# Feed-forward and output stages moved into the attention rows, and the PSUM angle banks regrouped from two sets of three to three sets of two

### Which function is being tuned?

```python
def ffn(x): return tanh(x @ W1 @ W2 @ W3 + bias)
x = x + 0.5 * ffn(layernorm(x))
h = layernorm(x)
q, k, v = (split_heads(h @ W.T + b) for W, b in ((Wq, bq), (Wk, bk), (Wv, bv)))   # (B, 16, L, 8)
sim = einsum('bhid,bhjd->bhij', q, k) / sqrt(8) / (abs(temperature) + 0.1)
scores = sum(alpha[:, f] * sin(2 * pi * sim / freq[f] + phi[:, f]) for f in range(5))
w = sigmoid(scores)
w = w / (sum(w, -1) + 1e-10)
x = x + layernorm((w @ v merged over heads) @ Wo.T + bo) * gamma + beta
x = x + 0.5 * ffn(layernorm(x))
```

### What was edited?

Only two rows go through a first stage of their own. The feed-forward of row b + 2 and the output projection and feed-forward of row b - 1 are done inside attention row b: their matrix products between the angle sets (one per set, in banks 6 and 7), their VectorE steps between the additions and between the halves, their tanh after a half's sines, and their inverse square roots on GpSimd. After the last row only that row's output remains. Normalising, which ScalarE did in part, is VectorE's now. h goes to the next row through SBUF, not DRAM. The six angle banks are shared as three sets of two: 80 sine instructions of 128 x 1024 per half take the place of 52 of 128 x 1536 and 2 of 128 x 1024. In the diff, `m` counts sine slots (0 to 39 of a half), `s` counts angle sets, and `set_of(m * BLOCKS)` is the set that holds the first block of slot m.

```diff
 SINS = 6
-SETS = 2
-BANKS_SET = 3
+SETS = 3
+BANKS_SET = 2
 MAGIC = 1.5 * 2.0 ** 23
...
+            write_image(0, 0)
+            sp.wait_ge(b_cst, IMAGE_CONSTS * 16)
+            sp.wait_ge(s_ones, 5)
+            load_pair(0, 0)
+            load_pair(0, 1)
+            write_image(0, 1)
...
+            first_transposes(0, 2, 1)
+            spread_tables()
+            first_transposes(1, 4, 1)
+            first_feed_forward(0, 3)
+            first_feed_forward(1, 0)
+            first_transposes(0, 2, 2)
+            first_transposes(1, 4, 2)
+            pe.wait_ge(f_c[0], 2)
+            pe.wait_ge(s_tables, 1)
+            for part in range(2):
+                project(BK_B, 1, part, hT, b_kps)
+            for part in range(2):
+                project(BK_A, 0, part, hT, b_qps)
+            for t in range(TC):
+                values(V_FIRST, 0, t)
 
 
...
+            X_T_FROM, X_FF_FROM, V1_FROM, OUT_FROM = (set_of(m * BLOCKS) for m in (5, 13, 18, 29))
+            X1_T_FROM, X2_T_FROM, V0_FROM = (set_of(m * BLOCKS) for m in (4, 9, 13))
+            X2_FF_FROM, KEYS_FROM, QUERIES_FROM = (set_of(m * BLOCKS) for m in (17, 22, 28))
...
+            def beside_first_half(b, s, first, further):
+
...
+                if further:
+                    if X_T_FROM <= s < X_T_FROM + TC:
+                        if s == X_T_FROM:
+                            pe.wait_ge(a_n1, b + 1)
+                            pe.wait_ge(b_xk, b + 1)
+                            if not first:
+                                pe.wait_ge(b_o, b * NQ - 1 + COPY_CREDIT)
+                        mm = transpose(BK_B, wa, s - X_T_FROM)
+                        if s == X_T_FROM + TC - 1:
+                            mm.then_inc(a_t1, 1)
+                    if X_FF_FROM <= s < X_FF_FROM + TC:
+                        if s == X_FF_FROM:
+                            pe.wait_ge(a_c1, b + 1)
+                            fill_bias(BK_B, 1)
+                        mm = token_product(BK_B, wa, wf[:, :], s - X_FF_FROM)
+                        if s == X_FF_FROM + TC - 1:
+                            mm.then_inc(a_ff, 1)
+                if V1_FROM <= s < V1_FROM + TC:
...
+            def beside_second_half(b, s, first, further, last):
+
+                if further and X1_T_FROM <= s < X1_T_FROM + TC:
+                    if s == X1_T_FROM:
+                        pe.wait_ge(a_n2, b + 1)
+                        pe.wait_ge(b_o, b * NQ + 1 + COPY_CREDIT)
+                    mm = transpose(BK_B, wa, s - X1_T_FROM)
+                    if s == X1_T_FROM + TC - 1:
+                        mm.then_inc(a_t2, 1)
+                if not first and X2_T_FROM <= s < X2_T_FROM + TC:
+                    if s == X2_T_FROM:
+                        pe.wait_ge(c_n, b)
+                        if further:
+                            pe.wait_ge(a_c2, b + 1)
+                        else:
+                            pe.wait_ge(b_o, b * NQ + 1 + COPY_CREDIT)
+                    x2_transposed(s)
+                if not last and V0_FROM <= s < V0_FROM + TC:
+                    if s == V0_FROM:
+                        pe.wait_ge(b_o, b * NQ + 2 + COPY_CREDIT)
+                        pe.wait_ge(b_h, (b + 1) * 16)
+                    values(BK_A, 0, s - V0_FROM)
...
+            def row(b, further, projected):
+                if further:
+                    pool.wait_ge(a_xvar, b + 1)
+                    nc.gpsimd.tensor_tensor(rs_x[:, :], var_x[:, :], mhalf[:, 0:TC], ALU.pow).then_inc(a_xrs, 1)
+                pool.wait_ge(n_var, b + 1)
+                nc.gpsimd.tensor_tensor(rs_12[:, :, :], var_12[:, :, :],
+                                        mhalf[:, :].rearrange("p (a t) -> p a t", a=2), ALU.pow).then_inc(n_rs, 1)
+                if further:
+                    pool.wait_ge(a_n2, b + 1)
+                    nc.gpsimd.tensor_tensor(xa[:, :, :], xa[:, :, :], beta_rows(), ALU.add).then_inc(a_xb, 1)
+                if projected:
+                    pool.wait_ge(c_xvar, b)
+                    nc.gpsimd.tensor_tensor(rs_x2[:, :], var_x2[:, :], mhalf[:, 0:TC], ALU.pow).then_inc(c_xrs, 1)
+
+            row(0, True, False)
...
+            def row(b, first, further):
+                sines(b, 0)
+                if further:
+                    act.wait_ge(a_ff, b + 1)
+                    act.activation(wa[:, :, :], by_token(BK_B), ACT.Tanh).then_inc(a_th, 1)
+                sigmoids(b, 0)
+                sines(b, 1)
+                if not first:
+                    x2_tanh(b)
+                sigmoids(b, 1)
...
+            def x_spread(b):
+
+                dve.wait_ge(a_x, (b + 1) * 16)
+                stats(st_x, xa).then_inc(a_xst, 1)
+                dve.wait_ge(a_xst, b + 1)
+                moments(mv_x, st_x).then_inc(a_xmv, 1)
+                dve.wait_ge(a_xmv, b + 1)
+                guard(var_x[:, :], mv_x[:, :, 1]).then_inc(a_xvar, 1)
+
+            def normalise_x(b):
+
+                dve.wait_ge(a_xrs, b + 1)
+                normalise(wa, xa, mv_x, rs_x).then_inc(a_n1, 1)
+
+            def copy_x_transposed(b):
+
+                dve.wait_ge(a_t1, b + 1)
+                nc.vector.tensor_copy(wa[:, :, :], by_token(BK_B)).then_inc(a_c1, 1)
+
+            def copy_x1_transposed(b):
+
+                dve.wait_ge(b_h, (b + 1) * 16)
+                dve.wait_ge(a_t2, b + 1)
+                nc.vector.tensor_copy(hTa[:, :], ps[:, BK_B, :]).then_inc(a_c2, 1)
+
+            def normalise_heads(n):
+
+                dve.wait_ge(c_lh, n * 16)
+                dve.wait_ge(c_lr, n * 16)
+                nc.vector.tensor_tensor(hc_flat, hc_flat, rc[:, :], ALU.mult).then_inc(c_on, 1)
+
+            def normalise_x2(n):
+
+                dve.wait_ge(c_xrs, n)
+                normalise(hc, xc, mv_x2, rs_x2).then_inc(c_n, 1)
+
+            def copy_x2_transposed(n):
+
+                dve.wait_ge(c_t, n)
+                nc.vector.tensor_copy(hc[:, :, :], by_token(BK_B)).then_inc(c_c, 1)
+
+            def make_out(n):
+
+                dve.wait_ge(c_th, n)
+                nc.vector.scalar_tensor_tensor(out=xc[:, :, :], in0=hc[:, :, :], scalar=0.5, in1=xc[:, :, :],
...
+            def layer_norms(b, n, further, projected):
+
+                if further:
+                    dve.wait_ge(a_th, b + 1)
+                    nc.vector.scalar_tensor_tensor(out=xa[:, :, :], in0=wa[:, :, :], scalar=0.5, in1=xa[:, :, :],
+                                                   op0=ALU.mult, op1=ALU.add).then_inc(a_x1, 1)
+                if projected:
+                    dve.wait_ge(c_y, n)
+                    stats(st_y, by_token(BK_A)).then_inc(c_yst, 1)
+                if further:
+                    dve.wait_ge(a_x1, b + 1)
+                    stats(st_x, xa).then_inc(a_st1, 1)
+                if projected:
+                    dve.wait_ge(c_yst, n)
+                    moments(mv_12[:, 1], st_y).then_inc(c_ymv, 1)
+                if further:
+                    dve.wait_ge(a_st1, b + 1)
+                    moments(mv_12[:, 0], st_x).then_inc(a_mv1, 1)
+                if projected:
+                    dve.wait_ge(c_ymv, n)
+                if further:
+                    dve.wait_ge(a_mv1, b + 1)
+                guard(var_12[:, :, :], mv_12[:, :, :, 1]).then_inc(n_var, 1)
+                dve.wait_ge(n_rs, b + 1)
+                if further:
+                    normalise(wa, xa, mv_12[:, 0], rs_12[:, 0]).then_inc(a_n2, 1)
+                if projected:
+                    for t in range(TC):
+                        last = nc.vector.scalar_tensor_tensor(out=hc[:, t, :], in0=by_token(BK_A)[:, t, :], scalar=mv_12[:, 1, t, 0:1],
+                                                              in1=gb_bc[:, 0, :], op0=ALU.subtract, op1=ALU.mult)
+                    last.then_inc(c_z, 1)
+                    dve.wait_ge(c_lx, n * 16)
+                    dve.wait_ge(c_z, n)
+                    for t in range(TC):
+                        last = nc.vector.scalar_tensor_tensor(out=xc[:, t, :], in0=hc[:, t, :], scalar=rs_12[:, 1, t:t + 1],
+                                                              in1=xc[:, t, :], op0=ALU.mult, op1=ALU.add)
+                    last.then_inc(c_x2, 1)
+                    dve.wait_ge(c_x2, n)
+                    stats(st_y, xc).then_inc(c_xst, 1)
+                    dve.wait_ge(c_xst, n)
+                    moments(mv_x2, st_y).then_inc(c_xmv, 1)
+                    dve.wait_ge(c_xmv, n)
+                    guard(var_x2[:, :], mv_x2[:, :, 1]).then_inc(c_xvar, 1)
+
+            def add_sines(b, half, beside):
...
+            def row(b, first, further, last):
+
+                def first_half(m):
+
+                    if m == 0 and further:
+                        x_spread(b)
+                    if m == 2:
+                        if not first:
+                            copy_pv(b - 1, NQ - 1)
+                        if further:
+                            normalise_x(b)
```

(209 more changed lines are left out.)

744 lines of the change are left out of this document (327 added, 417 removed).

### What did one profiled run look like?

How to read it: one execution, slowest core, us unless ns; L and a number is a source line. 1 busy time by engine, 2 the same in 40 slices (tenths; PEclk the granted TensorE clock), 3 DMA queues, 4 the chain that set the end, 5 groups by cost and what they waited for, 6 DMA issues and landing times.

```text
span 3179.3 us, 31565 instructions
## 1 busy us (share of the span) xinstructions
PE 2200.6 (69%) x8193; PEld 1101.0 (35%) x8193; DVE 2679.6 (84%) x2222; ACT 2996.1 (94%) x2326; POOL 108.2 (3%) x137
## 2 busy tenths in 40 slices
PE   5467766677677666767676676766776667767667
PEld 4333333333333333333333333333333333333335
DVE  6398797979899797979989797989979797998866
ACT  4399999999999999999999999999999999999955
POOL 3100000000000000000000000000000000000035
PEclk8599999989999998999999998999999998999965
DMA  4535344444534343443524434343434343453243
GB/s 128 174 83 141 75 110 100 102 101 98 131 82 127 79 108 96 108 107 87 147 65 122 94 99 112 95 121 84 132 84 104 99 109 95 96 138 71 54 117 98
DMA packets 95399, 331.67 MB, mean 104 GB/s; under 512 B 24059, under 2 KB 25090, under 8 KB 72706
## 3 DMA queue, kind: packets, MB, share of 16 engines
q1 hardware_dynamic: 95362, 331.24, 41.7%
HBM read 223.42 MB, written 107.74 MB: 104 GB/s over the span
## 4 chain that ended last, share of the span: by engine, by line
ACT 49%; issue 25%; PE 13%; DVE 9%; SPq 2%; DMA 1%; ACTq 1%; POOL 0%; DVEq 0%; POOLq 0%
ACT sins L862 36%; ACT acc L869 11%; DVE acc L1080 7%; PE ps L683 6%; PE ps L691 4%; ACT L869 1%; PE ps L623 1%; DMA acc<-in_L_attn_x 1%; PE ps L608 1%; PE ps L766 1%; PE ps L614 1%; ACTq L860 1%; SPq L405 0%; DVE sins L950 0%; ACT acc L832 0%
## 5 line engine op out<-in xcount | busy, mean ns | idle before, releaser
L862 ACT ACTIVATE sins<-ps 128x1536 f32<-128x1536 f32 (+1 forms) x1728 | 2304.1, 1555 | 19.7 <-PE ps L683 19.3
L683 PE MATMUL ps<-qt,kt 128*128 128x512 f32 x5120 | 1663.0, 435 | 609.5 <-ACT sins L862 589.7
L1080 DVE SCALAR_TENSOR_TENSOR acc<-acc,ratio,sins 128x2048 f32<-128x2048 f32 x768 | 1748.2, 2344 | 0.0
L683 PEld LDWEIGHTS ps<-qt,kt 128*128 128x128 f32 x5120 | 843.9, 190 | 1392.1 <-ACT sins L862 1271.6
L1080 DVE SCALAR_TENSOR_TENSOR acc<-sins,ratio 128x2048 f32<-128x2048 f32 x256 | 592.6, 2345 | 240.7 <-ACT sins L862 240.6
L691 PE MATMUL ps<-acc,v_s 128*32 128x512 f32 x2048 | 323.8, 752 | 262.2 <-ACT acc L869 262.2
L869 ACT ACTIVATE acc<-acc,alpha_s 128x2048 f32<-128x2048 f32 x256 | 488.0, 1989 | 0.4
L691 PEld LDWEIGHTS ps<-acc,v_s 128*32 128x32 f32 x2048 | 55.4, 122 | 522.3 <-ACT acc L869 440.8
L1089 DVE COPY o_sb<-ps 128x512 f32<-128x512 f32 x64 | 44.0, 687 | 153.1 <-PE ps L691 153.1
L832 ACT ACTIVATE acc<-ps 128x512 f32<-128x512 f32 x48 | 28.7, 597 | 96.5 <-PE ps L608 96.4
L800 POOL TENSOR_TENSOR acc<-acc,gb_bc 128x512 f32<-128x512 f32 x16 | 20.2, 1262 | 2915.0 <-DMA acc<-x_scratch 2914.8
(11 more groups left out here) (92 smaller groups left out, 566.7 us busy)
## 6 DMA issues: line engine op xcount, KB each, us to landing
qt<-q_image SPq DMA_DIRECT2D x512, 320.0 KB, 5.8
q_image<-q_hi SPq DMA_DIRECT2D x64, 640.0 KB
kt<-k_image SPq DMA_DIRECT2D x256, 128.0 KB, 6.8
k_image<-k_sp SPq DMA_DIRECT2D x192, 128.0 KB
q_image<-q_lo SPq DMA_DIRECT2D x32, 640.0 KB
acc<-in_L_attn_x SPq DMA_DIRECT2D x16, 256.0 KB, 3.0
x_scratch<-acc SPq DMA_DIRECT2D x16, 256.0 KB, 3.9
hT_scratch<-acc SPq DMA_DIRECT2D x16, 256.0 KB, 3.5
```

Source lines behind the costliest of these rows:

```text
L683: mm = nc.tensor.matmul(ps[:, (s % SETS) * BANKS_SET + i, :], kt[:, slot, a, P * kb:P * (kb + 1)], qt[:, slot, f, :], start=True, stop=True)
L862: act.activation(ring[:, at:at + hi - lo, :], ps[:, bank:bank + hi - lo, :], ACT.Sin, scale=-TWO_PI_DOWN).then_inc(b_sin, 1)
L1080: ins = nc.vector.scalar_tensor_tensor(out=acc[:, unit, :], in0=before, scalar=ratio[:, h, f - 1:f], in1=sins[:, m % SINS, :], op0=ALU.mul ...
```

### What were the times without the change?

| | |
|---|---|
| time, median of 3 runs | 3178.59 us (3176.61 to 3179.56) |
| the profiled execution | 3181.09 us, span 3179.3 us |
| ScalarE (ACT) busy | 2996.1 us, 94% |
| VectorE (DVE) busy | 2679.6 us, 84% |
| TensorE (PE) matmul busy | 2200.6 us, 69% |
| GpSimd (POOL) busy | 108.2 us, 3% |
| DMA | 331.67 MB, mean 104 GB/s |

### What was expected?

ScalarE's sines were taken to set the pace. From 3179 us, 187 saved at head and tail, 72 added for sines and tanh less present waits, 80 for stalls: 3144 us, range 3055 to 3215.

### What happened to the run time?

Slower: a run takes 0.72% more time than it did.

The changed kernel takes 3200.88 us (3199.68 to 3202.55, 4 runs) against 3177.97 us before: ratio 1.0072, 95% interval 1.0055 to 1.009. It is slower by 0.7%, not faster.

A forecast was written before the change was run, and what follows sets the result against it.

The forecast's parts named there:

- the table loads: On ScalarE inside the rows: two tanh add 1.2 us a row, 0.6 us each; no table load was counted for them.
- the head: Before the first sine: 151.7 us shrink to an estimated 58 us of stages that remain.
- the small waits: Before ScalarE's sines: the present waits for TensorE, 1.2 us a row, go.
- the waits for copies: TensorE waits for PSUM copies at slots 9 (second half) and 13 (first): ScalarE stalls 4.0 and 2.4 us in 14 rows.
- the tail: After the last sine: 151.5 us shrink to 58 us, the last sigmoids and one row's output.
- the short sines: ScalarE's half: 80 sine instructions replace 54; at 0.93 us each back to back, 160 take 149 us against 144.3 us.
- The rival way to slower: ScalarE's short sines don't overlap, costing 1.02 to 1.04 us each: 256 us more, about 3330 us; slower overall had chance 0.25.
- VectorE stays just under ScalarE: In the rows: some 18 us a row of new work fill most of VectorE's idle time, leaving it just under ScalarE.

### Why was the prediction wrong?

The forecast was 3144 us, faster by 1.1%; measured were 3200.9 us, slower by 0.7%. The time lies inside the given range (3055 to 3215), which was wide enough for both signs; the direction was wrong.

The main cause of the measured outcome is what the stages cost inside the attention rows, where ScalarE sets the pace: 190.8 us more in the stretch of the sines, against 169.3 us won at the two ends. Its largest part is that TensorE, taking its work in order, stands at two products of a row (the feed-forward of row b + 2, the transposes of row b - 1) for a PSUM copy that VectorE makes only behind eight or six additions; moving four products some slots later, and nothing else, took the kernel from 3200.9 to 3103.1 us, 98 us, and ScalarE's idle time before the sines from 98.5 to 9.4 us. The second part is the table loads around the tanh, worth 44 us: with the tanh behind the first sigmoid of its half instead of in front of it, the kernel took 3156.5 us. Either of the two alone turns the loss into a gain; with both gone it took 3061.8 us, 3.7% less than the kernel before.

Step by step:

- **Missed: the table loads.** The prediction charged each tanh with 0.6 us of ScalarE. A tanh placed between sines and sigmoids had a table load of 1.283 us in front of it, and the sigmoids behind it still needed theirs: 29 more loads, 37.2 us in the trace and 44 us by the experiment. With them the forecast is 3181 us, no longer faster; with the head's 18 us below it is slower. The page before could not show this, since its tanh stood in the outer stages, far from any sine; but it did show 32 loads before sines and 32 before sigmoids, so that two functions were known not to share a table, and a third put between them had to be asked after. Its trace also shows that behind sigmoids a tanh needs no load: the tanh of its last stage follow the last sigmoids without one (65 loads in all: 32, 32 and one at the start). In the Trainium skill, ScalarE: Activation LUTs, section "Table sets: the hidden batching unit", tanh is listed in the same set as sigmoid. The trace agrees in that a tanh moved behind the first sigmoid had no load (in that run it starts at 1203.77 us, as the sigmoid of 2.00 us from 1201.86 ends), while the changed kernel shows that the load placed for a tanh in front of sigmoids was not one that served them. Here the order in the program decided; which table that load brought, no trace shows.
- **Too small: the head.** It was put at 58 us, without a row behind the figure, and measured at 76.2. The split of q and k was done at 43 us, but the image's way through DRAM took until 73.7 us: the six stores of `k_image` alone kept the queue issuing for 12 us. From the timelines of the changed kernel, a row of the queue and TensorE's first angles:

```profile
46.92 11.99 SPq L381 DMA_DIRECT2D k_image<-k_sp  x6
...
73.67 2.90 PE L657 MATMUL ps<-qt,kt 128*128 128x512 f32 x6 [36.81 <-DMA kt<-k_image]
```

- **Missed: the small waits stay.** The prediction let the waits of the kernel before, 1.2 us a row, go with the third set. The 19.7 us of them became 18.8 us, nearly as much: a wait of 0.22 to 0.32 us after each change of half, and others of this size behind the large ones. That is 18 us more than forecast.
- **Right, in place and in size: the waits for copies.** The forecast was 4.0 us in the second half and 2.4 us in the first, 80 us in all; the trace shows 3.89 to 3.92 us 13 times and 1.77 to 2.77 us 13 times, 79.7 us, at the foretold places. Moving four products took the idle time from 98.5 to 9.4 us. These waits were counted against the change, but not as something that its placement alone decides.
- **Right: the tail.** 58 us foretold, 57.7 measured, though one of the unforeseen table loads lies in it; neither estimate of the ends was worked out from rows, so that this one came out is in part luck.
- **Right in mechanism, sized high: the short sines.** Two halves of the kernel before that differed by one short sine gave 0.93 us for it. In a run without gaps it is 70.69 / 77 = 0.918 us, and 2363.0 / 2560 = 0.923 in the changed kernel, so the regrouping cost 59 us of busy time and not 72. The rival way to slower, that every short sine takes its lone 1.02 us, did not happen.
- **Right: VectorE stays just under ScalarE.** Its new work was some 15 us a row and not 18; it is 86% busy, 89% with the products moved, and ScalarE waited 0.3 us for it.

With the table loads in the rows (36), the head (18), the small waits (18), the short sines (13 less) and the tanh (2 less, as there are 28 in the stretch and not 32) put in, the forecast of 3144 becomes 3144 + 36 + 18 + 18 - 13 - 2 = 3201 us.

The regrouping deserves its own verdict, because it depends on the rest. In the kernel before it costs 34 us (3213.9 us). With the stages in the rows it gains 7 us, little more than the noise (3208.0 us with two sets of three), because a spare set shortens the waits: with two sets of three the large ones are 4.57 or 4.58 us instead of 3.9 in the second half of a row and 3.2 to 4.1 us instead of 1.77 to 2.77 in the first. With the waits for copies and the loads removed it is neutral (3061.8 against 3062.8 us): 40 us more busy time against 40 us less idle time.

### What carries over to other kernels?

Work moved off the ends into a stretch that one engine paces costs whatever it adds to that engine, and that includes what it makes the other engines wait for: for each product slipped into an in-order queue, compute when its operand is ready and when the queue reaches it, and put it behind the later of the two. Here 98 us hung on four numbers. Where two groups of instructions of one engine overlap, take their busy time together before you subtract. Before an activation function is put between two others, look which function's table is active there and put it on the side that it shares. Judge the size of an instruction together with the number of sets in flight: larger instructions save busy time, more sets hide waits, and which is worth more changes with what else stands in the queue.

### What did the hardware show beyond the expectation?

A wait of TensorE can cost more than its length, because the clock can fall in it. The stretches around the 3.89 us wait of the changed kernel (from:to, length, busy us of TensorE and instructions, granted clock, DMA share, GB/s):

```profile
1150.00:1156.00 6.00, 4.89 (x14) 1.00 0.06 21
1156.00:1160.50 4.50, 0.08 (x1) 0.92 0.00 0
1160.50:1164.00 3.50, 3.43 (x11) 0.50 0.34 91
1164.00:1168.00 4.00, 4.00 (x14) 0.68 1.00 213
```

After some 4.5 us without work the granted clock stood at 0.50, that is 1.2 instead of 2.4 GHz, and the two products that refill a set took 1.20 to 1.22 us instead of 0.73, just when ScalarE had run dry. What this is worth can be read from the first halves of the rows, where TensorE stood for the same 2.32 to 2.34 us at the same copy of VectorE (the transposed row b + 2) in 13 rows. The first 1.5 us of TensorE after that stand, and ScalarE's wait, in one row and in another:

```profile
1263.73:1265.23 1.50, 1.50 (x8) 1.00 0.10 22
1265.15 1.02 ACT L927 ACTIVATE sins<-ps 128x1024 f32<-128x1024 f32 x1 [1.77 <-PE ps L657]
...
289.46:290.96 1.50, 1.50 (x4) 0.50 0.10 22
291.86 1.02 ACT L927 ACTIVATE sins<-ps 128x1024 f32<-128x1024 f32 x1 [2.77 <-PE ps L657]
```

Where the clock was still high, the two products of the refill took 0.71 us and ScalarE waited 1.77 us; where it had fallen, 1.20 and 2.77 us. All seven rows with the short wait (1.77 to 1.79 us) had the clock at 1.00 in this stretch and all six with the long one at 0.50: the lower clock cost ScalarE 1.0 us, some 6 us in all. By the Trainium skill, TensorE: Matmul & The Clock Gate, section "Part 1: The HAM clock gate", the array's clock is gated by how busy it has lately been, with two levels only; the trace agrees as far as it goes, with stretches at 1.00 and at 0.50, and means between them where a stretch spans a change. In the second halves all 13 waits are alike (3.89 to 3.92 us), so the clock's part in them is not measured.

A table load cost 1.28 us of ScalarE and almost nothing beside it: from the last sine's end to the tanh's start are 1.32 us (1218.40 to 1219.72), and without the load a half's end was 1.43 us shorter, with the overlaps that it won. The Trainium skill, ScalarE: Activation LUTs, section "What ACT_TABLE_LOAD costs", gives the same 1283 ns and adds a drain of about 1380 ns for a switch; no such drain shows here, and the measurement decides.
